# Routing by groups of chunks inside the Mamba stage, with its temporaries and the sums of y in PSUM

## The chip, the cores and the metric

The kernel runs on one core of a Trainium2 chip. The metric is the device time of one execution in microseconds. Before the change the median of 3 runs is 760.5 us (760.46 to 760.76). All rows of the profile come from one more execution, taken with the hardware profiler.

Engines: PE is TensorE (PEld its weight loads), DVE is VectorE, ACT is ScalarE, POOL is GpSimd, SP is SyncE. SBUF is the on-chip memory, PSUM the eight banks that TensorE writes its products to.

## The reference

One block of a sequence model on x of 2 × 2048 tokens × 256, all in fp32:

```python
x = layernorm(x + mamba(x))            # first half
x = layernorm(x + moe(x))              # second half
# mamba(u): zxbcdt = u @ in_proj_w; a 4-tap causal convolution and silu over x, B, C (768 channels)
#   dt = softplus(.. + dt_bias); A = -exp(A_log); 8 heads of 64
#   y = ssd(x*dt, A*dt, B, C) + D*x            a scan over time, state 64 x 128 per head
#   y = y * silu(z); y = y * rsqrt(mean(y**2) + eps) * norm_weight; return y @ out_proj_w
# moe(x): logits = x @ Wr (8 experts); probs = softmax(logits); each token goes to argmax(probs)
#   h = gelu(x @ W1[e] + b1[e]); out = p_max * (h @ W2[e] + b2[e])       256 -> 1024 -> 256
```

## The kernel before, in words

The tokens are cut into 32 chunks of 128 (`NC`), a chunk of either batch in turn. There are three stages, and each engine has its own instruction list written out by hand, with semaphores between them.

**Prologue** (to about 40 us). u is loaded, transposed on TensorE into `uT`, dt of all chunks is computed (VectorE, lines 943 to 964), and `chunk_sums` (L574) forms sums of A over the chunks on TensorE. ScalarE turns them into exponentials (`sums_exp`, L788). L603 and L606 multiply the transposed output projection by the router's weights, so that each chunk's output product also gives 8 columns of router logits; ScalarE copies that product out (L820).

**Mamba stage.** `mamba_steps` runs 32 + `LAG` (5) steps. In step t every engine works on several chunks: TensorE computes the channels of chunk t (L555); for chunk t-1 the segment sums (L651, two halves into banks 5 and 6), transposes (L660, L665), C·B (L666) and z (L672); for chunk t-4 the output product with logits (L620); for chunk t-2 the products of y (L633 within the chunk into bank 5, L636 from the state into bank 6) and of the state (L699); for chunk t-3 the transposes of y (L689). VectorE runs the convolution taps (L990, nine in either half), masks (L1000), decays (L1006, into `em`), xdt (L1014), and the y steps of chunk t-2, interleaved with the residual steps of chunk t-4: y = bank6·e (L1023), logits (L1029), residual (L1032), y = bank5 + y (L1036), statistics (L1041), y = y + xD (L1045), L1048, y = y·zs (L1052), and the state (L1057). `q_yv` counts four y steps per chunk. ScalarE does the last tap (L807), exponentials (L850), copies (L856, L861, L885), silu (L867, L891), the normalised rows x1 (L872) and the sum of squares (L880). GpSimd decays the state (L428), scales x (L434, L437), builds the masked values `ub` (L444), and takes powers of -1/2 (L451 to L464). SyncE loads u again as `u_res` (two buffers, L388) and stores x1 to HBM (L383).

**Routing.** After the last chunk VectorE works on all 32 chunks at once (L1075 to L1161): logits are corrected by the mean, softmax, argmax, prefix sums over 32 chunks in five doublings (L1102), then one-hot matrices of blocks and slots (L1139 to L1146) which TensorE multiplies (L713) into a table of token numbers for 39 blocks of 128 slots. Each operation waits for the one before (`rv`). The experts' last weights are loaded from ScalarE's queue in steps 34 and 35 (L835, L837).

**Blocks.** For each of 39 blocks (`BLOCKS`) of tokens of one expert: GpSimd gathers 128 rows of x1 by the table (L489), TensorE transposes them (L731), VectorE copies the expert's W1 (L1174), TensorE multiplies (L742, then L754), ScalarE does gelu (L915), VectorE the residual and layer norm (L1187 to L1198), and GpSimd scatters the rows to the output (L496).

The functions as they stand:

Of the kernel before, what the change touches and what calls it, by code (L numbers as in the profile page):

```python
# [11 lines left out]
I32 = mybir.dt.int32  # L12
# [16 lines left out]
COLS = BLOCKS + BLOCKS % 2  # L29
AHEAD = 4  # L30
ROWS = 6
KD, KF, KI = D // P, FF // P, DI // P
# [6 lines left out]
CW = N_MASKS * P + COLS + NE + NC + P  # L39
ARENA = 48200  # L40
FILLS = 8
# [4 lines left out]
LAG = 5  # L46
# [10 lines left out]
ROUTE_ONEHOT = 11  # L57


def constants():  # L60
    k, m = np.arange(P)[:, None], np.arange(P)[None, :]
    masks = [k == m, k <= m, k > m, k < m]
    c, rest = np.zeros((P, CW), np.float32), N_MASKS * P
    for n, mask in enumerate(masks):
        c[:, n * P:(n + 1) * P] = mask
    c[:, rest:rest + COLS] = np.arange(COLS)
    c[:, rest + COLS:rest + COLS + NE] = NE - np.arange(NE)
    chunk = np.arange(NC)
    c[:, rest + COLS + NE:CW - P] = (chunk % NB) * L + (chunk // NB) * P + k + 1
    c[:, CW - P:] = np.arange(P)  # L70
    return c
# [8 lines left out]
def on(c):  # L80

    return 0 <= c < NC
# [19 lines left out]
def build(nc, u, in_proj_w, conv_w, conv_b, dt_bias, a_log, d_param, norm_w, out_proj_w,  # L102
          wr, w1, b1, w2, b2, consts, out):
    x1_rows = nc.dram_tensor("x1_rows", [T + 1, D], F32, kind="Internal").ap()
    ctx = ExitStack()
    with ctx:
# [4 lines left out]
        GT = 4  # L111
        values = 3
        one_pass = ctx.enter_context(nc.sbuf_tensor("one_pass", [P, P + max(2 * NH * P, 2 * GT * P + values * NC * COLS)],
                                                    F32R))
        ub = [one_pass[:, n * NH * P:(n + 1) * NH * P].rearrange("p (h l) -> p h l", h=NH) for n in range(2)]
        mask_gt = one_pass[:, one_pass.shape[1] - P:]
        oh_slot = [one_pass[:, n * GT * P:(n + 1) * GT * P].rearrange("p (g s) -> p g s", g=GT) for n in range(2)]
        oh_blk = (one_pass[:, 2 * GT * P:2 * GT * P + values * NC * COLS]
                  .rearrange("p (v c b) -> p v c b", v=values, c=NC))
# [22 lines left out]
        iota_blk = cst[:, N_MASKS * P:N_MASKS * P + COLS]  # L142
        prio = cst[:, N_MASKS * P + COLS:N_MASKS * P + COLS + NE]
        ids1 = cst[:, N_MASKS * P + COLS + NE:CW - P]
        iota_slot = cst[:, CW - P:CW]
        ones = carve(P)
        half_neg = carve(2)
        gelu_touch = carve(1)
# [5 lines left out]
        s_wr = carve(NE)  # L154
# [3 lines left out]
        b1_col = carve(NE, KF)  # L158
        b2_rep = carve(NE, D)
        idx_f = carve(COLS)  # L160
        idx_z = carve(COLS)
        idx_i = carve(COLS).bitcast(I32)
        prob_blk = carve(COLS)
        eb_f = carve(COLS)
        eb_i = carve(COLS).bitcast(I32)
        temp_start = at[0]
        xg = [carve(D) for _ in range(ROWS)]
        yo = [carve(D) for _ in range(4)]
        xgT = [carve(KD, P) for _ in range(2)]
        w1_cur = [carve(KD, FF) for _ in range(2)]  # L170
        b1_cur = [carve(KF) for _ in range(2)]
        hT = [carve(KF, P) for _ in range(2)]
# [3 lines left out]
        assert at[0] <= ARENA  # L176

        at[0] = temp_start
        lt = carve(NC, NE)
        ex = carve(NC, NE)  # L180
        onehot = carve(NC, NE)
        pref = [carve(NC // 2 + NC, NE) for _ in range(2)]
        ends = [carve(NE // 2 + NE) for _ in range(2)]
        small = carve(16, NC)
        PROB_HI = 7
        blk_eq = carve(NC, COLS)
        ge = carve(COLS, NE)
        tiny = carve(16, NE)
# [13 lines left out]
        a_all = carve(NC, NH)  # L202
# [10 lines left out]
        cbm = [carve(P) for _ in range(2)]  # L213
        b_sb = [carve(P) for _ in range(2)]
        ssq = carve(2)
        rms = carve(2)
        bst = [carve(6) for _ in range(2)]
        u_res = [carve(D) for _ in range(2)]
# [14 lines left out]
        junk = carve(DI)  # L233
        assert at[0] <= wtotal, (at[0], wtotal)
        at[0] = em_at
# [5 lines left out]
        dtT = carve(NB, P)  # L241
        assert at[0] <= em_at + 2 * NH * P
# [992 lines left out]
```

## Time and profile before

| | |
|---|---|
| median of 3 runs | 760.5 us |
| the profiled execution, and its span | 761.61 us, 759.8 us |
| mean granted clock of TensorE, share of full speed | 0.952 |
| TensorE busy | 690.8 us (91%), 4946 products |
| VectorE busy | 520.9 us (69%), 1397 instructions |
| ScalarE busy | 431.3 us (57%) |
| GpSimd busy | 429.1 us (56%) |
| L990, the taps on VectorE | 576 of 342 ns, 154.4 us |
| L742 and L754, the experts' products | 148.4 and 141.0 us |

The span runs from the first to the last instruction; the execution's own time is 1.8 us longer. A busy share is a mean over stages of different kinds, so it says little of what one stage waits for. A row of a timeline gives the start, the duration, the engine, the line, what is written and read, the count of instructions merged into it, and in brackets the idle time ahead of it and what ended that.

### The profile page before, as it was taken

What the parts mean: (1) busy time and instruction counts of PE and PEld (TensorE: products, weight loads), DVE (VectorE), ACT (ScalarE), POOL (GpSimd) and SP (SyncE); (2) the same over time, 40 slices, a digit from 0 to 9 for tenths busy, and PEclk for the clock granted to TensorE, in tenths of its full rate; (3) what the DMA queues carried; (4) which work ended last, traced back from release to release, by engine and by line L of the source; (5) the groups of instructions that cost most, each with busy time, mean ns of one, the idle gap of its engine ahead of it and who ended that gap; (6) DMA issues with size and microseconds to landing.
All of it is one profiled execution on the core that took longest, in us unless ns stands there. A gap on an engine that the chain in (4) does not pass through costs nothing.

```text
span 759.8 us, 14803 instructions
## 1 busy us (share of the span) xinstructions
PE 690.8 (91%) x4946; PEld 569.8 (75%) x4946; DVE 520.9 (69%) x1397; ACT 431.3 (57%) x996; POOL 429.1 (56%) x504
## 2 busy tenths in 40 slices
PE   6788999999999999999998146999999999999993
PEld 4565777777777777777765036999999999999993
DVE  2769999999999999999995592444444444444442
ACT  2577888888888888888883102333343343333430
POOL 0056787788778778778784053344454444444422
PEclk9899999999999999999998556999999999999997
DMA  8563010010014000020004601010111101101100
GB/s 270 189 221 119 1 29 29 15 29 28 15 30 139 15 30 28 16 84 29 18 26 143 247 1 42 28 42 29 39 35 33 42 30 42 43 28 37 33 6 0
DMA packets 30667, 42.96 MB, mean 57 GB/s; under 512 B 4637, under 2 KB 25761, under 8 KB 30466
## 3 DMA queue, kind: packets, MB, share of 16 engines
q1 hardware_dynamic: 23186, 27.46, 10.9%
q0 software_dynamic: 3744, 9.31, 4.0%
q10 hardware_dynamic: 3664, 5.24, 2.1%
q8 instruction: 42, 0.69, 0.4%
q14 instruction: 31, 0.25, 0.1%
HBM read 33.61 MB, written 9.31 MB: 56 GB/s over the span
## 4 chain that ended last, share of the span: by engine, by line
PE 80%; DVE 5%; issue 2%; DMA 2%; POOL 1%; ACT 0%; POOLq 0%; DVEq 0%
PE bank L742 19%; PE bank L754 18%; PE bank L555 10%; PE bank L620 7%; PE bank L672 6%; PE bank L633 4%; PE bank L636 4%; PE bank L651 3%; PE bank L699 3%; PE bank L660 2%; PE bank L689 2%; PE bank L731 1%; DMA arena<-in_L_attn_u 1%; PE bank L666 1%; DVE one_pass L1142 1%
## 5 line engine op out<-in xcount | busy, mean ns | idle before, releaser
L990 DVE SCALAR_TENSOR_TENSOR arena<-bank,arena 128x128 f32<-128x128 f32 x576 | 154.4, 342 | 15.1 <-ACT arena L807 14.9
L742 PE MATMUL bank<-arena 128*128 128x128 f32 x1248 | 148.4, 277 | 0.3 <-issue 0.3
L742 PEld LDWEIGHTS bank<-arena 128*128 128x128 f32 x1248 | 145.1, 195 | 0.7 <-issue 0.6
L754 PE MATMUL bank<-arena 128*128 x624 | 141.0, 379 | 0.0
L444 POOL TENSOR_TENSOR one_pass<-arena 128x1024 fp32r<-128x1024 f32 x64 | 120.1, 1898 | 36.5 <-ACT arena L792 36.5
L915 ACT ACTIVATE arena<-bank,arena 128x128 f32<-128x128 f32 x312 | 89.2, 369 | 85.2 <-PE bank L742 85.2
L754 PEld LDWEIGHTS bank<-arena 128*128 128x128 f32 x624 | 115.6, 190 | 14.1
L555 PEld LDWEIGHTS bank<-arena 128*128 128x128 f32 x768 | 94.5, 195 | 18.2 <-issue 14.9
L555 PE MATMUL bank<-arena 128*128 128x131 f32 x768 | 95.3, 281 | 3.2 <-DVE arena L990 3.2
L1187 DVE TENSOR_TENSOR arena<-bank,arena 128x256 f32<-128x256 f32 x39 | 16.6, 425 | 117.3 <-PE bank L754 117.3
L503 POOL TENSOR_SCALAR arena<-arena 128x1 f32<-128x1 f32 x39 | 8.9, 229 | 137.8 <-DVE arena L1196 137.8
L907 ACT COPY arena<-bank 128x256 f32<-128x256 f32 x39 | 14.5, 373 | 124.5 <-PE bank L731 124.5
L807 ACT ACTIVATE arena<-bank,arena 128x128 f32<-128x128 f32 x192 | 70.5, 459 | 4.2 <-PE bank L555 3.9
L620 PEld LDWEIGHTS bank<-arena 128*128 128x128 f32 x256 | 49.4, 194 | 25.4 <-issue 14.5
L620 PE MATMUL bank<-arena 128*128 128x264 f32 x256 | 64.4, 394 | 3.1 <-DVE arena L1032 3.1
L489 POOL DMA_INDIRECT arena<-x_rows,arena x39 | 57.9, 1485 | 11.1 <-issue 8.2
L434 POOL TENSOR_TENSOR arena<-arena 128x512 f32<-128x512 f32 x32 | 33.3, 1042 | 53.5 <-ACT arena L856 53.5
L672 PE MATMUL bank<-arena 128*128 128x512 f32 x128 | 60.3, 593 | 0.0
L1174 DVE COPY arena<-arena 128x2048 f32 x39 | 47.6, 1220 | 11.3 <-PE bank L742 10.2
L496 POOL DMA_INDIRECT out<-arena x39 | 40.8, 1046 | 17.7 <-issue 10.1
L885 ACT COPY arena<-bank 128x512 f32<-128x512 f32 x32 | 18.8, 587 | 44.5 <-PE bank L689 44.5
L633 PEld LDWEIGHTS bank<-arena 128*64 128x64 f32 x1024 | 32.5, 137 | 15.4 <-issue 10.6
(171 smaller groups left out, 1172.2 us busy)
## 6 DMA issues: line engine op xcount, KB each, us to landing
arena<-in_L_ffn_W SPq DMA_DIRECT2D x11, 1024.0 KB, 5.7
arena<-in_L_ffn_W ACTq DMA_DIRECT2D x5, 1024.0 KB, 8.8
arena<-in_L_attn_u SPq DMA_DIRECT2D x16, 256.0 KB, 5.7
arena<-in_L_attn_u SPq DMA_DIRECT2D x32, 128.0 KB, 2.1
x_rows<-arena SPq DMA_DIRECT2D x32, 128.0 KB, 1.7
arena<-in_L_attn_in_proj_w SPq DMA_DIRECT2D x1, 1280.0 KB, 9.7
arena<-in_L_ffn_b SPq DMA_DIRECT2D x1, 1024.0 KB, 4.7
arena<-x_rows,arena POOLq DMA_INDIRECT x39, 3.3
```

The costliest lines, as they stand in the source:

```text
L444: pool.tensor_tensor(ub[part], heads(values_, c, P), masks[:, M_LE, :].unsqueeze(1) .broadcast_to([P, NH, P]), ALU.mult).then_inc(q_ub, 1)
L489: pool.indirect_dma_start(xg[c % ROWS], None, x1_rows[:, :], bass.IndirectOffsetOnAxis(ap=idx_i[:, c:c + 1], axis=0), bounds_check=limit_i ...
L555: mm = pe.matmul(conv_in(m, 0, HALO + P), w_in[:, k, lo:lo + P], u_cols(c, k, 0, HALO + P), start=(k == 0), stop=(k == KD - 1))
L620: mm = pe.matmul(bank[3][:, 0:D + NE], yT[:, k, :], w_out[:, k, :], start=(k == 0), stop=(k == KI - 1))
L633: pe.matmul(bank[5][lo:lo + HD, h * HD:(h + 1) * HD], em[p][:, h, lo:lo + HD], xdt[p][:, h, :], start=True, stop=True)
L672: mm = pe.matmul(bank[2][:, :], u_cols(c, k, HALO, P), w_in[:, k, 0:DI], start=(k == 0), stop=(k == KD - 1))
L742: mm = pe.matmul(bank[(1, 6)[p] + m // 4][:, (m % 4) * P:(m % 4 + 1) * P], w1_cur[p][:, k, m * P:(m + 1) * P], xgT[p][:, k, :], start=(k = ...
L754: mm = pe.matmul(bank[3 + p][:, 0:D], hT[p][:, k, :], w2_sb[:, bass.ds(e, 1), k, :] .rearrange("p o d -> p (o d)"), start=(k == 0), stop=( ...
L807: mm = act.activation(cv[p][:, m, :], conv_in(m, HALO, P), ACT.Identity, bias=cb_sb[:, m:m + 1], scale=cw_sb[:, m, HALO:TAPS])
L915: mm = act.activation(hT[p][:, m, :], bank[(1, 6)[p] + n][:, (m % 4) * P:(m % 4 + 1) * P], ACT.Gelu, bias=b1_cur[p][:, m:m + 1])
L990: dve.scalar_tensor_tensor(out=cv[p][:, m, :], in0=conv_in(m, k, P), scalar=cw_sb[:, m, k:k + 1], in1=cv[p][:, m, :], op0=ALU.mult, op1=AL ...
L1174: dve.tensor_copy(w1_cur[p].rearrange("p k f -> p (k f)"), w1_sb[:, bass.ds(e, 1), :, :] .rearrange("p o k f -> p (o k f)")).then_inc(g_cu ...
```

## The change

The routing is done during the Mamba steps, for groups of chunks: six of 4, three of 2 and two of 1 (`GROUPS`). Three steps behind a group's last chunk VectorE picks the experts (six operations), then adds up the counts (one operation per chunk); one step later TensorE multiplies the one-hot matrix by a mask for the ranks, ScalarE forms the exponentials, and VectorE computes each token's slot (four operations). GpSimd scatters (token number, probability) of each chunk, 8 bytes per token, to an HBM table `slots` with 4096 places per expert; SyncE has filled this table beforehand. The first eight blocks are static: the first 128 slots of expert 0 to 7, which SyncE loads in one transfer. The entries of the other 31 blocks are gathered by GpSimd, one block ahead, by a small block table that VectorE computes during block 0. The stage has 39 steps (`LAG` 7).

The router's weights are centred at the start, which takes the place of the later correction by the mean. `u_res` has six buffers. The y steps keep their sums in bank 6, and no VectorE operation of the stage reads two SBUF tensors. The scaling of the mean square moves from GpSimd to ScalarE. The loads of the last expert weights move to SyncE, behind the fourth row gather. In the prologue chunk_sums(1) moves behind L603.

The diff, cut to its core:

```diff
+GROUPS = [(lo, 4) for lo in range(0, NC - 8, 4)] + [(lo, 2) for lo in range(NC - 8, NC - 2, 2)] + [(NC - 2, 1), (NC - 1, 1)]
+def scatter_steps():   # chunk -> step: lo + n + 5 (or + 4) at the earliest, one per step, two from step 30
+def due(t, after):
+    return [g for g, (lo, n) in enumerate(GROUPS) if lo + n + after == t]
...
 # SyncE
+            sp.wait_ge(s_slots, 16 * NC)
+            mamba_done(sp)
+            sp.dma_start(entries[:, 0:STATIC, :], slots.rearrange("(e s) x -> s e x", e=NE)[0:P, :, :]).then_inc(g_static, 16)
+            sp.wait_ge(g_x[AHEAD - 1], 16)
+            expert_dma(sp, s_late[5], 5, (1,)); expert_dma(sp, s_late[6], 6); expert_dma(sp, s_late[7], 7)
...
 # GpSimd, in a step
-                    pool.tensor_scalar(rms[:, p:p + 1], ssq[:, p:p + 1], 1.0 / DI, EPS, ALU.mult, ALU.add)
+                for c in at_step(scatter_steps(), t):
+                    wait(pool, r_place, PLACE * (group_of(c) + 1))
+                    pool.indirect_dma_start(slots, bass.IndirectOffsetOnAxis(ap=slot_i[:, c:c + 1], axis=0), pairs[:, c, :], ...)
 # GpSimd, in a block
+                if STATIC <= c < BLOCKS:
+                    pool.indirect_dma_start(entries[:, c, :], None, slots, ..idx_i[:, c - STATIC:c - STATIC + 1]..)
...
 # TensorE, prologue
-            chunk_sums(1)
             pe.wait_ge(s_wte, KD)
...             (the products of L603)
             mm.then_inc(s_wx, 1)
+            chunk_sums(1)
 # TensorE, in a step
-                    wait(pe, q_yv, 4 * (c - 1) + 2)          # ahead of the y products
+                    wait(pe, q_yv, 4 * (c - 1) + 4)
-                    wait(pe, q_yv, 4 * (c - 2) + 2)          # ahead of L651
                     for n in range(2):
+                        wait(pe, q_yv, 4 * (c - 2) + 2 + 2 * n)
+                        # last in a step, for the group due four steps behind its last chunk
+                        pe.matmul(ranks, masks[:, M_LT, :], flat(onehot[g % 2][:, 0:n, :]), start=True, stop=False)
+                        pe.matmul(ranks, ones, flat(before[g % 3][:, 0:n, :]), start=False, stop=True).then_inc(r_rank, 1)
...
 # ScalarE, in a step
+                    for j in range(n):
+                        act.activation(ex[:, j, :], lt[:, j, :], ACT.Exp, scale=rstd[:, lo + j:lo + j + 1],
+                                       accum_out=total[:, j:j + 1]).then_inc(r_exp, 1)
+                    act.activation(msq[:, p:p + 1], ssq[:, p:p + 1], ACT.Identity, bias=eps_col, scale=1.0 / DI)
...
 # VectorE
+            dve.tensor_copy(prio_ps, prio).then_inc(s_prio, 1)     # ahead of step 0
+            dve.wait_ge(s_prio, 1)
 # its order in a step (each pick_ and place_ call is one small operation, only where a group is due):
-   bank6*e -> y; logits; u_res; bank5 + y -> y; bn_stats; y + xD -> y; bn_aggr; y * zs -> y; state
+   bank6*e -> bank6; logits; u_res; pick_max; bank5 + xD -> y; pick_gap; bn_stats; pick_first; bank6 + y -> bank6;
+   pick_lowest; bn_aggr; pick_onehot; bank6 * zs -> y; pick_copy; place_rank; state; place_prob; place_slot; place_index
+   # count_before(j): between the first taps of the next step
```

## Rows read from the trace of the kernel before

**Rows 1.** Stretches: from:to length, each engine's busy us (count), clock, DMA share, GB/s

```profile
90.00:400.00 310.00, 308.22 (x2373) 230.16 (x2372) 296.33 (x841) 263.73 (x518) 245.00 (x275) 1.00 0.11 34
424.70:455.80 31.10, 10.71 (x36) 8.60 (x36) 28.04 (x77) 3.11 (x4) 10.61 (x16) 0.50 0.20 67
462.99:751.83 288.84, 285.07 (x1946) 266.82 (x1946) 120.93 (x269) 103.04 (x350) 123.27 (x151) 0.99 0.11 32
```

**Rows 2.** The timeline of one step of the Mamba stage

```profile
237.47 2.42 DVE L990 SCALAR_TENSOR_TENSOR arena<-bank,arena 128x128 f32<-128x128 f32 x9 [0.29 <-ACT arena L807]
...
240.18 1.29 DVE L1006 TENSOR_TENSOR arena<-bank,arena 128x512 f32<-128x512 f32 x2
...
242.21 1.15 PE L633 MATMUL bank<-arena 128*64 128x64 f32 x32
...
244.89 0.59 ACT L885 COPY arena<-bank 128x512 f32<-128x512 f32 x1 [1.42 <-PE bank L689]
...
245.07 0.22 DVE L1029 SCALAR_TENSOR_TENSOR arena<-bank,arena 128x8 f32<-128x8 f32 x1
...
245.20 0.48 DVE L1032 SCALAR_TENSOR_TENSOR arena<-bank,arena 128x256 f32<-128x256 f32 x1
...
247.23 0.69 DVE L1052 TENSOR_TENSOR arena<-arena 128x512 f32<-128x512 f32 x1
...
248.15 1.17 PE L651 MATMUL bank<-one_pass 128*128 128x512 f32 x4
...
248.83 0.87 DVE L990 SCALAR_TENSOR_TENSOR arena<-bank,arena 128x128 f32<-128x128 f32 x3 [0.30 <-ACT arena L807]
```

**Rows 3.** Groups of instructions by line, 90 to 400 us: xcount, busy, mean ns, idle

```profile
L1045 DVE TENSOR_TENSOR arena<-arena 128x512 f32<-128x512 f32 x27 | 18.2, 676 | 0.0
```

**Rows 4.** The timeline of an early step

```profile
64.97 1.53 POOL L428 TENSOR_TENSOR arena<-arena 128x512 f32<-128x512 f32 x1
65.63 1.41 DVE L1052 TENSOR_TENSOR arena<-arena 128x512 f32<-128x512 f32 x1
```

**Rows 5.** The timeline of the prologue's end

```profile
36.48 0.71 PE L582 MATMUL bank<-arena 128*128 128x128 f32 x4
...
37.97 1.95 PE L603 MATMUL bank<-arena 128*128 128x8 f32 x16 [0.55 <-ACT arena L816]
...
38.52 4.95 DVE L990 SCALAR_TENSOR_TENSOR arena<-bank,arena 128x128 f32<-128x128 f32 x18
...
39.77 0.59 PE L606 MATMUL bank<-arena 128*128 128x8 f32 x4
```

**Rows 6.** The timeline of the stage's last steps

```profile
404.08 1.15 PE L633 MATMUL bank<-arena 128*64 128x64 f32 x32
...
404.89 0.69 DVE L1052 TENSOR_TENSOR arena<-arena 128x512 f32<-128x512 f32 x1
...
413.22 0.56 ACT L885 COPY arena<-bank 128x512 f32<-128x512 f32 x1
...
414.78 3.86 PE L620 MATMUL bank<-arena 128*128 128x264 f32 x8 [3.09 <-DVE arena L1032]
...
421.48 0.48 DVE L1032 SCALAR_TENSOR_TENSOR arena<-bank,arena 128x256 f32<-128x256 f32 x1 [2.58 <-DMA arena<-in_L_attn_u]
```

**Rows 7.** The timeline of the routing, small dependent operations

```profile
436.24 0.57 DVE L1116 TENSOR_TENSOR arena<-arena 128x8 f32<-128x8 f32 x3
```

**Rows 8.** The timeline of the blocks' start

```profile
456.37 1.81 POOL L489 DMA_INDIRECT arena<-x_rows,arena  x1 [2.91 <-DVE arena L1161]
...
462.99 6.43 PE L742 MATMUL bank<-arena 128*128 128x128 f32 x32 [0.27 <-issue]
```

**Rows 9.** DMA issues: count, KB each, us from issue to landing

```profile
arena<-in_L_ffn_W ACTq DMA_DIRECT2D x5, 1024.0 KB, 8.8
...
arena<-x_rows,arena POOLq DMA_INDIRECT x39, 3.3
...
arena<-in_L_attn_in_proj_w SPq DMA_DIRECT2D x1, 8.0 KB, 2.5
```

More of the change, by code:

```diff
@@ L45 @@
 SP_STEPS = 19
-LAG = 5
+LAG = 7
 EXPERT = KD * FF + KF * D
@@ L56, with group_of, picks, x1_steps @@
 PARTS = [(0, NC // 2), (NC // 2, NC)]
-ROUTE_ONEHOT = 11
+GROUPS = [(lo, 4) for lo in range(0, NC - 8, 4)] + [(lo, 2) for lo in range(NC - 8, NC - 2, 2)] + [(NC - 2, 1), (NC - 1, 1)]
+GMAX = 4
+PICK, PLACE = 6, 4
+TOP_AT, FIRST_AT, HOT_AT, PRIO_AT = 264, 272, 304, 504
+def group_of(c):
+    return next(g for g, (lo, n) in enumerate(GROUPS) if lo <= c < lo + n)
+def picks(g):
+    return sum(PICK + n for _, n in GROUPS[:g])
+def scatter_steps():
+    steps, in_step = {}, {}
+    for lo, n in GROUPS:
+        for c in range(lo, lo + n):
+            t = lo + n + 4 + (lo + n + 4 <= NC)
+            while in_step.get(t, 0) == (1 if t < NC - 2 else 2):
+                t += 1
+            in_step[t] = in_step.get(t, 0) + 1
+            steps[c] = t
+    return steps
+def x1_steps():
+    return {lo + j: min(lo + n + 4 + j, max(lo + n + 4, NC)) for lo, n in GROUPS for j in range(n)}
+def at_step(steps, t):
+    return [c for c in range(NC) if steps[c] == t]
+def due(t, after):
+    return [g for g, (lo, n) in enumerate(GROUPS) if lo + n + after == t]
 def constants():
@@ L175, in build @@
         rstd2 = [carve(2) for _ in range(2)]
[L176 to L182, printed above, removed]
-        ends = [carve(NE // 2 + NE) for _ in range(2)]
[L184 to L188, printed above, removed]
+        idx_f = carve(COLS)
+        idx_i = carve(COLS).bitcast(I32)
+        eb_f = carve(COLS)
+        eb_i = carve(COLS).bitcast(I32)
+        ge = carve(COLS, NE)
+        sel = carve(COLS, NE)
+        ends = [carve(NE // 2 + NE) for _ in range(2)]
+        tiny = carve(8, NE)
         assert at[0] <= ARENA, at[0]
@@ L618, in out_product @@
                     wait(pe, q_r, 4 * (c - 1) + 2)
+                    if c == 0:
+                        pe.wait_ge(s_prio, 1)
+                    for g in due(t, 4):
+                        wait(pe, r_pick, picks(g + 1))
                     for k in range(KI):
@@ L1168, in bstep @@
+            expert = {}
             def bstep(i):
```

588 lines of the change are left out of this document (338 added, 250 removed).

## The prediction

> **What bounds the kernel now.** I read the table of engines by stretch first. In the long middle of the Mamba stage (90 to 400 us) TensorE is busy 308 of 310 us at full clock and VectorE 296; in the block stage TensorE is busy 285 of 289 us; between them lie 31 us in which VectorE works alone and the granted clock is 0.50 (1.2 GHz) [rows 1]. So there are three stages with three limits: TensorE with VectorE 4% behind it, a serial routing stage, TensorE again. Second, the timeline of one step [rows 2]: the step's first taps (L990) start at 237.47 and again at 248.83, so a step is 11.36 us (11.33 as the mean I use), and VectorE is idle only 0.30 us of it, before those taps. The cushions between the engines are small. L1006 ends at 241.47 and TensorE's L633, which needs it, starts at 242.21: 0.7 us. L1052 ends at 247.92, and the second half of L651 starts at about 248.7: 0.8 us. ScalarE is idle 1.42 us before L885.
>
> **What the change does not touch.** There are still 39 blocks of one length, (751.83 − 462.99)/39 = 7.4 us with the slow first one [rows 1], bound by TensorE. GpSimd gets one more gather (8 bytes per row) for each of 31 blocks: 1.0 to 1.8 us by the nearest row [rows 8], on an engine busy 123 of 289 us [rows 1], so 3.2 becomes 4.5 us of 7.25, and it is issued a block ahead. If that cover were gone each would cost up to 1.8 us, 56 in all. The last five expert loads (5 MB) move behind the fourth row gather; at 8.8 us each [rows 9], no overlap assumed, they need 44 us, with overlap as two in one pair about half; the first is used by block 5, 36 us after block 0. Cost nothing; bound, 8 us once. The block table (25 small operations, some 6 us) lies beside the first gather and the first block. I cost this stage at 0.
>
> **The start: +3.5 us.** chunk_sums(1) moves behind the 16 products of L603. Now its first product starts at 36.48 and the first taps of step 0 at 38.52, 2.04 us later [rows 5]. L603 starts at 37.97 in either order, since it waits for ScalarE's copies, and takes about 1.8; then the sums start at 39.8, and the taps at 41.8. The priorities' copy to PSUM and the wait for it stand in front of the taps: one dependent small operation, 0.2 us [rows 7]. So 42.0 against 38.5. What follows waits for these taps, so nothing hides it (bounds 1.5 to 4). The router's column sums and centring at the very start lie beside the loads: 0 (bounds 0 to 0.5).
>
> **The Mamba steps: +4.5 us.** VectorE gets 14 operations on 8 to 32 columns per group of four chunks: 6 picks, 4 counts, 4 to place. Their price is bounded from both sides: below by the distance of two starts with no dependence, L1029 at 245.07 to L1032 at 245.20, 0.13 us [rows 2]; above by three operations that each wait for the one before, 0.57 for three, 0.2 each with the gaps [rows 7]. They are placed between the long operations, so that only the index copy and perhaps a count wait for their forerunner: I take 0.13, near the first row, and 0.1 for the waits, 1.9 us per group. Idle time takes in 4 × 0.30 = 1.2. The products (`y`) give nothing back: an addition with two SBUF inputs (L1045) takes 0.68 us [rows 3], and those with a PSUM input (L1006) 1.29 for two [rows 2]. That leaves +0.7 per group on VectorE. On TensorE the two rank products of a group (8 to 32 columns) are four records, as L606's, which take 0.59 us with their start [rows 5]; inside the stream a part of that is hidden, and I take 0.4 per group (bounds 0.1 and 0.6); the wait between the halves of L651 costs 0 to 0.1 per step. The two engines' additions lie beside each other, since each drains the other's lag. In the picking step five small operations (0.65) stand ahead of the product with zs, against a cushion of 0.8; in the placing step VectorE is 0.5 to 0.9 late at L1006, against 0.7: 0.2 us shows. Together 0.6 us per group, over 32 steps 8 × 0.57 = 4.5. ScalarE's four exponentials (some 1.3 us per group) and the scaled mean square (0.25 per step) fit in its 1.42 [rows 2] but for about 0.3 in one step of four, which lies under VectorE's lag. Writing the y sums to PSUM has no row with both sides in PSUM on VectorE: I take the same length, bounds 0 and 0.2 us per step.
>
> **A rule that matters here.** At 64.97 and 65.63 a GpSimd product of SBUF tensors and L1052, with two SBUF inputs, overlap; they take 1.53 and 1.41 us [rows 4], where L1052 takes 0.69 in its usual place [rows 2]. The Trainium skill (SBUF — State Buffer, "SBUF: two separate sides") says that such a pair takes turns, each holding the shared ports for its whole instruction. By that rule the trace agrees, and the change removes a collision that in the steady steps hardly happens, so it saves nothing now and only keeps the added work from causing it.
>
> **Routing and the first block: −24.0 us.** The first product of block 0 starts at 462.99 [rows 8]. The new chain to it, from the last steps [rows 6]:
> 1. The y products of chunk 31 now wait for the last y step of chunk 30. L1052 ends at 405.58, so they start at 405.9, not 404.08: +1.8. In ScalarE's order the square of chunk 31 stands behind two normalised chunks, whose group waits for GpSimd, and the mean square: +1.6. yT was ready at 413.78 (L885), is now at 417.2. The 3 us for which L620 and L1032 waited for rows of u are gone, with six buffers.
> 2. L620 of chunk 31: 3.86 us at the low clock, 2.0 at the high one; 3.3 taken: 420.5.
> 3. VectorE: two residual steps 0.8, statistics 0.7, six picks and a count one after another 7 × 0.2: 423.4. Then rank products 0.8 at the low clock and 0.6 for the slots: 424.8.
> 4. GpSimd scatters chunk 30 and then 31, each some 1.0 to 1.8: 0.7 of queue, and 3.3 from issue to landing, as a row gather [rows 9]: 428.8.
> 5. SyncE loads the entries of the eight static blocks, 8 KB in 1024 pieces. An 8 KB load of 256 pieces lands in 2.5 [rows 9]; bounds 2.5 and, four times that, 10; 3.5 taken: 432.3.
> 6. From the issue of the first row gather to the first product 462.99 − 456.37 = 6.6 [rows 8]: 438.9.
> So 439.0, and 24.0 us less. The clock will again be low for the first block, as now.
>
> **The sum.** +3.5 + 4.5 − 24.0 = −16.0. The profiled execution took 761.6 (its span is 759.8), so 745.6; the median of the runs is 1.1 lower, so 744.5.
>
> **The rivals.**
> A. *Every small operation at its full price.* L1029 takes 0.22 but hides 0.09 of it [rows 2]. If none is hidden, 14 × 0.2 + 0.1 − 1.2 = 1.7 per group, 8 × 1.7 = 13.6 instead of 4.5: 753.5. The Trainium skill (VectorE: DVE Perf Modes, "The DRAIN you can't avoid") says that an operation starts only when the pipe is empty, and to count operations, not semaphores; by that rule this is what comes. The starts 0.13 apart speak against it.
> B. *The hand-over is slow.* The static entries at 10 us and the scatters at 1.8 each: +6.5 + 1.5: 752.5. For it: thousands of tiny pieces have no row; against: nothing else moves at that time.
> C. *The steps cost nothing and the chain is 3 us shorter*: 744.5 − 7.5 = 737. For it: VectorE's lag of one step in four may drain fully, and L620 may run at the high clock.
> D. *VectorE becomes the bound of every step* (slower). The gain of the rest is 24.0 − 3.5 = 20.5 us, 0.64 per step; it is eaten once VectorE's added work passes 0.30 + 0.64 = 0.94 us per step. With small operations at 0.22 (3.5 × 0.22 = 0.77) and 0.2 for sums in PSUM that is 0.97; with the loop from the product with zs through L651, the exponentials and L1006 closing late in half of the steps, 0.1 more: 0.77 × 32 = 24.6 in place of 4.5: 764.5. Each end would have to come out at its worst.
> E. *The routing moved but the chain did not shorten*, because the tail of 39 steps stretches by as much: 760.
>
> **How the numbers follow.** Forecast 0.53, A 0.15, B 0.14, C 0.12, D 0.04, E 0.02. The likeliest is 744.5, its own range 739 to 750. The range of 8 in 10 must reach into A, B and C: 736.5 to 754. A change of under 0.2% (1.5 us) could not be told from none: faster 0.95, same 0.01, slower 0.04.
>
> **What would show it.** The first taps of step 0 near 42.0; the period of a step near 11.5 with VectorE's idle under 0.2; L1052's successor at 0.68 and no operation of 1.4; the first product of block 0 about 24 us minus the 8 of the earlier stages, so near 447; then 7.25 per block. Wrong would be: a period at or over 11.8 (A, D), over 6 us from the entries' load to its landing (B), or a block stage with waits for expert weights or entries.

## The result, and the profile after

The changed kernel takes 757.06 us (median of 6 runs, 753.73 to 758.13), against 760.71 us (760.46 to 761.31) for the kernel before on the same chip: 0.9943 of its time, interval 0.9928 to 0.9957. It is 0.6% faster, where 2.1% was forecast, and 757.06 lies above the range that ended at 754. The profiled execution took 757.28 us with a span of 755.4 us, against 761.61 and 759.8.

Four instants cut the span into the prediction's parts: the start of the z product of the fifth chunk (L777 in the changed kernel, L672 before; the first of its four records), that of the last chunk, the first expert product (L839, before L742) and the issue of the last scatter to the output (L580, before L496).

| us | before | after | predicted | measured |
|---|---|---|---|---|
| start to the fifth z product | 91.31 | 94.00 | +3.5 | +2.7 |
| fifth to last z product, 27 steps | 305.44 | 314.94 | +4.5 | +9.5 |
| last z product to first expert product | 66.24 | 47.28 | −24.0 | −19.0 |
| first expert product to last scatter | 289.08 | 288.89 | 0 | −0.2 |
| last scatter to the end of the span | 7.73 | 10.29 | not considered | +2.6 |
| sum | 759.8 | 755.4 | −16.0 | −4.4 |

So three parts are off: the steps by 5.0, the hand-over by 5.0, the end by 2.6, and 0.8 comes back at the start.

The table of engines by stretch, after the change (columns as in [rows 1]):

```profile
90.00:400.00 310.00, 308.66 (x2344) 229.94 (x2343) 300.72 (x922) 271.86 (x584) 230.54 (x212) 1.00 0.10 31
418.00:449.00 31.00, 13.55 (x82) 10.46 (x82) 19.64 (x86) 8.23 (x22) 12.69 (x20) 0.76 0.07 18
456.20:745.10 288.90, 284.90 (x1948) 266.71 (x1946) 126.85 (x269) 103.34 (x350) 166.13 (x183) 0.99 0.16 51
```

Against [rows 1]: in the middle of the Mamba stage VectorE's busy time rose from 296.3 to 300.7 of 310 us, TensorE's stayed, yet fewer products were begun in it (2344 for 2373). The block stage is as long as before, with 43 us more on GpSimd, which stay hidden. The stretch in which VectorE worked alone for 31 us is gone; what stands in its place, the second line, is a chain in which no engine is full.

Two neighbouring steps, one that picks experts and one that places tokens, in the timeline of the changed kernel (columns as in [rows 2]):

```profile
218.50 0.18 DVE L1115 TENSOR_REDUCE arena<-bank 128x4 f32<-128x32 f32 x1
218.60 0.17 DVE L1238 BATCH_NORM_AGGREGATE arena<-arena 128x2 f32<-128x6 f32 x1
218.72 0.20 DVE L1121 TENSOR_TENSOR bank<-bank,arena 128x32 f32<-128x32 f32 x1
218.83 0.68 DVE L1243 TENSOR_TENSOR arena<-bank,arena 128x512 f32<-128x512 f32 x1
...
219.18 1.17 PE L754 MATMUL bank<-one_pass 128*128 128x512 f32 x4
...
219.52 0.68 DVE L1250 TENSOR_TENSOR arena<-bank,arena 128x512 f32<-128x512 f32 x1
...
220.31 0.63 PE L763 MATMUL bank<-arena 128*128 128x128 f32 x4
...
226.64 0.68 DVE L1201 TENSOR_TENSOR arena<-bank,arena 128x512 f32<-128x512 f32 x1
...
226.75 0.60 PE L794 MATMUL bank<-arena 128*128 128x128 f32 x4
227.53 1.10 PE L804 MATMUL bank<-arena 128*128 128x512 f32 x2 [0.19 <-issue]
228.47 0.30 PE L740 MATMUL bank<-arena 128*128 128x32 f32 x2
228.61 0.39 PE L741 MATMUL bank<-arena 128*128 128x32 f32 x2
228.83 2.93 PE L639 MATMUL bank<-arena 128*128 128x131 f32 x24
...
231.59 0.49 DVE L1164 CAST arena<-arena 128x4 int32<-128x4 f32 x1
```

Here one sees what the small operations cost and what they don't. Each lasts 0.17 to 0.20 us, but the next starts 0.10 to 0.12 after it begins: slightly under the lower of the prediction's two prices, not rival A's. And one sees what was missed. TensorE's state product L804 starts at 227.53, though the products ahead of it (L794) end at 227.35 and it usually starts 0.43 behind their start; it has waited for L1201 (xdt), which ends at 227.32. Only then come the four rank records, and only behind these the channels of the next chunk (L639), on which the next step's taps wait.

The picking step has a wait of its own. The transposes of the next chunk (L763) wait for the state operation L1250, in front of which all six picks stand. It ends at 220.20 and L763 starts at 220.31. Counted from the z product ahead of them, L1250 ends at 10.63 and L763 starts at 10.73; in a step without routing these are 9.91 and 10.55. The second half of L754 waits for nothing: L1243 ends at 219.51, and the third of the four products starts at 219.73, at the usual distance from the second.

The distance of successive z products gives each step's length. Before, all but the last are 11.31 to 11.36 us. After, the cycle of four is 11.31, 11.32, 11.53 (picking), 12.19 (placing), so a group of four costs 0.21 + 0.87, about 1.07 us, and not 0.57. Six such groups make 6.4 us; the last three steps, with the small groups, take 11.45, 12.04 and 13.02 for 11.35, 11.32 and 10.81 before, 3.0 us more.

The last steps and the hand-over in the timeline of the changed kernel (they answer to [rows 6] and [rows 8]):

```profile
404.74 0.70 PE L754 MATMUL bank<-one_pass 128*128 128x512 f32 x2 [0.80 <-DVE arena L1224]
...
406.62 1.04 PE L754 MATMUL bank<-one_pass 128*128 128x512 f32 x2 [1.18 <-DVE arena L1243]
...
427.02 3.55 PE L711 MATMUL bank<-arena 128*128 128x264 f32 x8 [3.26 <-DVE arena L1138]
...
432.99 2.03 PE L711 MATMUL bank<-arena 128*128 128x264 f32 x8 [1.47 <-DVE arena L1138]
...
438.81 1.92 POOL L544 DMA_INDIRECT slots<-arena  x1 [0.46 <-DVE arena L1164]
...
439.38 1.23 DVE L1319 COPY arena<-arena 128x2048 f32<-128x2048 f32 x1 [0.61 <-ACT arena L965]
...
440.59 1.22 DVE L1319 COPY arena<-arena 128x2048 f32<-128x2048 f32 x1
441.03 1.62 POOL L544 DMA_INDIRECT slots<-arena  x1 [0.30 <-issue]
...
446.71 0.37 SPq L465 DMA_DIRECT2D arena<-slots  x1
...
451.52 1.06 POOL L574 DMA_INDIRECT arena<-x_rows,arena  x1 [8.87 <-DMA arena<-slots]
...
456.22 1.06 PE L839 MATMUL bank<-arena 128*128 128x128 f32 x4
```

Two things to read in it. The output product L711 waits 3.26 and 1.47 us for L1138, the counts, which are the last to read the picks' temporaries: these lie in bank 3, into which L711 writes. And the two last scatters take 1.92 and 1.62 us to issue while VectorE copies an expert's W1 twice (L1319); then 4.1 us pass until they have landed and SyncE can load the static entries (446.71), and 4.8 more until that load has landed (451.52).

The last row of GpSimd's own queue before and after:

```profile
L106 POOLq DRAIN  x1: 7755/7755/7755, 751.8 to 751.8; - x1
```

```profile
L161 POOLq DRAIN  x1: 10287/10287/10287, 744.9 to 744.9; - x1
```

After its last DMA GpSimd drains, for 7.76 us before and 10.29 after the change (durations in ns). Nothing runs beside it and the span ends with it, so those 2.5 us are paid in full.

### The profile page after: what moved, and what is told of

The parts are those of the page before. It is cut to its first block and busy times, and to the rows that moved or that the text cites. A ratio compares the mean times of both kernels' runs of the same rounds, so it can differ in the third digit from the quotient of the medians.

```text
span 755.4 us, 15002 instructions
## 1 busy us (share of the span) xinstructions
PE 690.7 (91%) x4956; PEld 568.6 (75%) x4956; DVE 519.2 (69%) x1492; ACT 450.3 (60%) x1092; POOL 459.7 (61%) x470
## 5 line engine op out<-in xcount | busy, mean ns | idle before, releaser
L839 PE MATMUL bank<-arena 128*128 128x128 f32 x1248 | 148.2, 277 | 0.0
L839 PEld LDWEIGHTS bank<-arena 128*128 128x128 f32 x1248 | 145.1, 195 | 0.1
L851 PE MATMUL bank<-arena 128*128 (+1 forms) x624 | 141.0, 379 | 0.0
L639 PEld LDWEIGHTS bank<-arena 128*128 128x128 f32 x768 | 94.5, 196 | 17.0 <-issue 14.2
L639 PE MATMUL bank<-arena 128*128 128x131 f32 x768 | 96.2, 282 | 5.6 <-DVE arena L1177 5.6
L711 PEld LDWEIGHTS bank<-arena 128*128 128x128 f32 x256 | 49.1, 193 | 26.9 <-issue 20.0
L711 PE MATMUL bank<-arena 128*128 128x264 f32 x256 | 64.0, 393 | 4.7 <-DVE arena L1138 4.7
L1319 DVE COPY arena<-arena 128x2048 f32 (+1 forms) x39 | 50.2, 1289 | 25.4 <-PE bank L839 14.9
L777 PE MATMUL bank<-arena 128*128 128x512 f32 x128 | 60.9, 598 | 0.0
L574 POOL DMA_INDIRECT arena<-x_rows,arena x39 | 45.3, 1162 | 20.3 <-issue 11.4
L565 POOL DMA_INDIRECT arena<-slots,arena x31 | 52.4, 1690 | 6.1 <-issue 6.1
L580 POOL DMA_INDIRECT out<-arena x39 | 42.1, 1080 | 17.6 <-issue 10.0
## 6 DMA issues: line engine op xcount, KB each, us to landing
arena<-in_L_ffn_b SPq DMA_DIRECT2D x1, 1024.0 KB, 10.4
```

The source lines that it names most:

```text
L565: pool.indirect_dma_start(entries[:, c, :], None, slots, bass.IndirectOffsetOnAxis(ap=idx_i[:, c - STATIC:c - STATIC + 1], axis=0), bounds ...
L574: pool.indirect_dma_start(xg[c % ROWS], None, x1_rows[:, :], entry(c), bounds_check=limit_in, oob_is_err=False).then_inc(g_x[c % ROWS], 16)
L639: mm = pe.matmul(conv_in(m, 0, HALO + P), w_in[:, k, lo:lo + P], u_cols(c, k, 0, HALO + P), start=(k == 0), stop=(k == KD - 1))
L711: mm = pe.matmul(bank[3][:, 0:D + NE], yT[:, k, :], w_out[:, k, :], start=(k == 0), stop=(k == KI - 1))
L777: mm = pe.matmul(bank[2][:, :], u_cols(c, k, HALO, P), w_in[:, k, 0:DI], start=(k == 0), stop=(k == KD - 1))
L839: mm = pe.matmul(bank[(1, 6)[p] + m // 4][:, (m % 4) * P:(m % 4 + 1) * P], w1_cur[p][:, k, m * P:(m + 1) * P], xgT[p][:, k, :], start=(k = ...
```

## The experiments

All medians are set against runs of the kernel before on the same chip. "Parts" are those of the table above.

**The sums back in front of the router's products** (undoes one part):

```diff
+            chunk_sums(1)
             pe.wait_ge(s_wte, KD)
 ...                                # the products L690
-            chunk_sums(1)
 # ScalarE: sums_exp(1) back in front of the copies as well
```

> The changed kernel with the prologue's order of before: chunk_sums(1) and its exponentials ahead of the products of L690. If the later first taps (41.45 against 38.52 us) are passed on whole, they come back to about 38.7 and the time falls by 2.7 us, to 754.4. The rival, that the early steps wait for something else anyway (the expert loads, four in a row from 22.9 us), expects first taps earlier but the fifth step where it was, and 757 us.

Measured: 754.97 us (750.16 to 755.61), ratio 0.9894 (0.9858 to 0.9929); the first taps at 39.23 instead of 41.45. Steps, hand-over, blocks and end stay within 0.3 us. The prologue's end in the changed kernel, then in this one:

```profile
35.43 1.03 PE L684 MATMUL bank<-arena 128*128 128x128 f32 x8
...
39.61 0.69 PE L671 MATMUL bank<-arena 128*128 128x128 f32 x4
...
41.45 2.68 DVE L1177 SCALAR_TENSOR_TENSOR arena<-bank,arena 128x128 f32<-128x128 f32 x10
```

```profile
36.12 1.03 PE L684 MATMUL bank<-arena 128*128 128x128 f32 x8
...
36.99 0.61 PE L671 MATMUL bank<-arena 128*128 128x128 f32 x4
...
39.23 4.74 DVE L1176 SCALAR_TENSOR_TENSOR arena<-bank,arena 128x128 f32<-128x128 f32 x18
```

As in [rows 5], the taps come some 2 us behind the sums' first product, wherever that stands. The 2.2 us between the two first taps are less than the order costs, because in this kernel the prologue ahead of it ran 0.7 later: L684, the products in front of the reordered part, starts at 36.12 and not at 35.43. From the start of these products to the first taps it is 6.02 to 6.03 us in the seven profiles with the changed order, 3.11 to 3.12 in the three with this order, and 2.92 to 2.94 in the three of the kernel before and its variants (there the products are L595). So the order costs 2.9 us, and 0.2 more is left for the priorities' copy, which stands in front of the taps in either case. L684 itself starts at 33.68 to 35.82 in the seven profiles and at 36.12 to 36.30 in the three; whether the order has a part in that isn't shown.

**The y sums in SBUF again**, with the routing still in the steps:

```diff
-                    dve.tensor_tensor(off_chunk, off_chunk, heads(e_all, c), ALU.mult)
+                    dve.tensor_tensor(y[p], off_chunk, heads(e_all, c), ALU.mult)
-                    (bank 5 + xD -> y;  bank 6 + y -> bank 6;  bank 6 * zs -> y)
+                    (bank 5 + y -> y;   y + xD -> y;           y * zs -> y)
```

> The changed kernel with the y steps' operands of before: sums in SBUF, two additions or products of two SBUF inputs per step, all waits of TensorE as they are. Theory A (the PSUM sums protect the steps): VectorE's lag moves L1243 and L1234 against GpSimd's products, some wait 0.7 us as L1052 did once before, and the Mamba steps grow by 5 to 20 us in all. Theory B (the collision hardly happens, as in the steps of before): the steps keep 11.33 and 1.07 us per group, and the time stays within 1 us of 757.

Measured: 765.46 us (764.63 to 770.08), ratio 1.007 (1.004 to 1.0101): slower than the kernel before. The 27 steps take 324.20 us instead of 314.94, with steps of 12.6, 12.1, 11.5 and 12.2, and the hand-over is unchanged (46.95). Groups by line, 90 to 400 us, in this kernel:

```profile
L1235 DVE TENSOR_TENSOR arena<-arena 128x512 f32<-128x512 f32 x26 | 32.0, 1232 | 0.0
L1164 DVE CAST arena<-arena 128x4 int32<-128x4 f32 x6 | 6.1, 1024 | 0.2
```

and of the changed kernel:

```profile
L1243 DVE TENSOR_TENSOR arena<-bank,arena 128x512 f32<-128x512 f32 x27 | 18.6, 689 | 0.0
L1234 DVE TENSOR_TENSOR bank<-bank,arena 128x512 f32<-128x512 f32 x27 | 18.5, 684 | 0.0
L1209 DVE TENSOR_TENSOR bank<-bank,arena 128x512 f32<-128x512 f32 x26 | 18.1, 697 | 2.2 <-PE bank L727 1.6
L1164 DVE CAST arena<-arena 128x4 int32<-128x4 f32 x6 | 2.7, 444 | 0.2
```

The addition with two SBUF inputs (L1235), 676 ns in the kernel before [rows 3], takes 1232 once the routing has shifted GpSimd's work in time: in the two steps ahead of the picking step GpSimd's decay of the state (L502), a product of two SBUF tensors, starts 8.8 and 8.2 us after the z product, and before the change (L428) 10.4, when the additions were over. One case in the timeline of this kernel:

```profile
245.68 1.89 DVE L1235 TENSOR_TENSOR arena<-arena 128x512 f32<-128x512 f32 x1
245.95 1.05 POOL L502 TENSOR_TENSOR arena<-arena 128x512 f32<-128x512 f32 x1
```

So the PSUM sums gain nothing against the steps of before, and save 9.3 us of what the rest of the change would otherwise have cost. With both sides in PSUM the operation takes as long as with one (684 and 697 against 689). The Trainium skill (SBUF — State Buffer, "SBUF: two separate sides") says that a VectorE operation with two SBUF inputs and a GpSimd operation that reads SBUF exclude each other for a whole instruction; this trace agrees: 245.68 + 1.89 ends 0.57 after GpSimd's product does, nearly the addition's own 0.68. The addition's record starts 0.27 ahead of the product's, while GpSimd still issues a scatter (244.86 to 245.92), so the two starts alone don't say which came first.

**xdt ahead of the second taps:**

```diff
-                if on(t):
-                    taps(t, par, 1)
                 ...                                # xdt, L1201
+                if on(t):
+                    taps(t, par, 1)
```

> The changed kernel with xdt (L1201) ahead of the second half of the taps. Theory A: 0.35 of the 1.07 us that a group costs is L804 waiting for L1201, which reads the bank that L804 writes; with xdt 2.4 us earlier this goes, six to eight times, and the Mamba steps fall by 2 to 3 us, to 754.5. Theory B: VectorE's whole lag is what counts; then the wait reappears at another product and the time stays at 757.

Measured: 754.01 us (751.72 to 756.42), ratio 0.9912 (0.9879 to 0.9946). The placing step falls from 12.19 to 11.77, and the other three of a cycle stay (11.31, 11.32, 11.53); all 27 take 311.65, 3.3 less. TensorE in the placing step of this kernel:

```profile
225.54 0.60 PE L794 MATMUL bank<-arena 128*128 128x128 f32 x4
225.97 1.02 PE L804 MATMUL bank<-arena 128*128 128x512 f32 x2
```

L804 now starts 0.43 behind L794, against 0.78 before the edit; with the longer record of the delayed product that makes the 0.42 us that each group of four gains. Six groups give 2.5 of the 3.3 us, the last three steps the other 0.8. The picking step stays at 11.53, as its wait is another.

**The rank products twice:**

```diff
                         pe.matmul(ranks, masks[:, M_LT, :], flat(onehot[g % 2][:, 0:n, :]), start=True, stop=False)
+                        pe.matmul(ranks, ones, flat(before[g % 3][:, 0:n, :]), start=False, stop=True)
+                        pe.matmul(ranks, masks[:, M_LT, :], flat(onehot[g % 2][:, 0:n, :]), start=True, stop=False)
                         pe.matmul(ranks, ones, flat(before[g % 3][:, 0:n, :]), start=False, stop=True)
```

> The changed kernel with each group's two rank products done twice. Theory A: TensorE sets the pace of a group's placing step, and its two products with the lost prefetch are 0.4 to 0.5 of the 1.07 us a group costs; doubling adds 0.3 to 0.45 us to that step and 2.5 to 3.5 us from the fifth z product to the last. Theory B: VectorE's lag sets it and the products lie beside; then the step stays at 12.19 us.

Measured: 756.86 us (2 runs), ratio 0.9942 (0.9923 to 0.9961): in the whole time nothing stands out, but the step tells: 12.63 instead of 12.19, in each cycle, and 317.60 for the 27 steps instead of 314.94. The four added records in the timeline:

```profile
228.67 0.30 PE L740 MATMUL bank<-arena 128*128 128x32 f32 x2
228.81 0.39 PE L741 MATMUL bank<-arena 128*128 128x32 f32 x2
229.03 0.39 PE L742 MATMUL bank<-arena 128*128 128x32 f32 x2
229.26 0.39 PE L743 MATMUL bank<-arena 128*128 128x32 f32 x2
229.48 2.93 PE L639 MATMUL bank<-arena 128*128 128x131 f32 x24
```

The second pair costs 0.45 of the step, its full time in TensorE's stream. Taking the first pair to cost as much, a group's 1.07 is 0.42 (xdt) + 0.45 (ranks) + 0.2 (the picks in front of L1250, in the picking step), and these come one behind the other. The first two are shown by an edit each, the 0.2 is read from the trace alone.

**The W1 copies after the slots have landed:**

```diff
+                        dve.wait_ge(s_slots, 16 * NC)          # ahead of the first W1 copy only
```

> The changed kernel, in which VectorE's first copy of expert weights waits for all slot scatters to have landed. Theory A: the last two scatters take 1.92 and 1.62 us of GpSimd instead of 1.0 because two copies from SBUF to SBUF (L1319, 1.23 us each) run at that time; without them the scatters take 1.0 each, the last lands 1.5 us earlier and the first product comes 1.5 us earlier: 755.5. The copies, the second one and the table then lie beside the entries' load and the gather. Theory B: the scatters are slow by themselves behind an idle GpSimd; they keep 1.9 and 1.6 and nothing changes or the copies' delay costs up to 1 us.

Measured: 754.6 us (751.59 to 755.89), ratio 0.9922 (0.9902 to 0.9943); the hand-over 44.14 instead of 47.28, 3.1 less. Its timeline:

```profile
435.21 1.09 POOL L544 DMA_INDIRECT slots<-arena  x1 [0.46 <-DVE arena L1164]
436.61 0.97 POOL L544 DMA_INDIRECT slots<-arena  x1 [0.30 <-issue]
441.15 0.37 SPq L465 DMA_DIRECT2D arena<-slots  x1
...
445.96 1.06 POOL L574 DMA_INDIRECT arena<-x_rows,arena  x1 [8.38 <-DMA arena<-slots]
```

From the first of the two scatters to the load it is 5.94 us, against 7.90 (438.81 to 446.71) with the copies beside them, 2.0 less. But the changed kernel's profile is the longest of its kind: in the seven profiles with the copies beside the scatters this stretch takes 7.06 to 7.90 us, 7.42 as a mean, and in the three without 5.94 to 6.27, 6.08 as a mean. So the copies cost about 1.3 us, near the 1.5 that was expected. The other 1.1 us lies ahead of the scatters, which start 28.7 us after the last z product instead of 29.9; there the edit changes nothing, and the eight products of one L711 took 2.89 us instead of 3.55, so I read it as TensorE's clock in a stretch where it is low at times (0.76 as a mean above). In the five other profiles that keep the last picks in PSUM they start at 29.8 to 30.9. The Trainium skill (SBUF — State Buffer, "SBUF: two separate sides") says that GpSimd cannot write a DMA's descriptors while VectorE runs an fp32 copy from SBUF to SBUF; by that rule the trace agrees: 1.92 and 1.62 us to issue beside the copies, 1.09 and 0.97 without.

**The picks of the last groups with temporaries in SBUF:**

```diff
+IN_SBUF = 8
+            first_of = lambda g: first_sb if g >= IN_SBUF else first_ps     # and so for top, hot, prio
...
-                        wait(pe, r_pick, picks(g + 1))                    # ahead of L711
+                        wait(pe, r_pick, picks(min(g + 1, IN_SBUF)))
```

> The changed kernel, in which the picks of the last three groups (chunks 28 to 31) keep their temporaries in SBUF, and the output product no longer waits for those picks. Theory A: the output products of chunks 30 and 31 start 3.3 and 1.5 us late (L711 waits for L1138), since product and temporaries share bank 3; without that the first product of block 0 comes 3 to 4 us earlier and the time falls to 753.5. Theory B: the squares and the scatters on ScalarE and GpSimd are as late as the picks; then most of it is waited for elsewhere and under 1.5 us comes off.

Measured: 754.54 us (754.25 to 754.75), ratio 0.991 (0.9895 to 0.9926); the hand-over 44.94, 2.3 less. The wait for bank 3 cost 2.3 us, less than the 3 to 4 expected. Chunk 31's yT is ready 20.6 us after the last z product instead of 22.8; 20.5 was predicted.

**More indirect gathers in the kernel before.** For 31 of the 39 blocks GpSimd issues one more gather, whose rows nobody uses:

```diff
+                if 8 <= c < BLOCKS:
+                    wait(pool, g_more, 16 * (c - 8))
+                    pool.indirect_dma_start(zrow, None, x1_rows[:, :], ..idx_i[:, c:c + 1]..).then_inc(g_more, 16)
```

> The kernel before with 31 more gathers of 128 rows in the block stage, into a tile nobody reads, one per block from the ninth. Between the last scatter's issue and the end of the span lie 7.7 us before and 10.3 us in the changed kernel and its variants, where GpSimd's last drain takes 7.8 and 10.3 us. Theory A: this drain grows with the number of indirect transfers issued (78 before, 141 changed: 0.04 us each), so 109 of them end 1.25 us later, at 9.0 us. Theory B: it grows with the number of semaphores or with the transfers in the Mamba stage; then it stays at 7.7. The block period should stay 7.25 in either case.

Measured: 763.55 us (761.5 to 763.78), ratio 1.0027 (1.0013 to 1.0041), span 762.0. The row of GpSimd's last drain:

```profile
L106 POOLq DRAIN  x1: 10287/10287/10287, 751.5 to 751.5; - x1
```

The same 10287 ns as in the changed kernel, with none of the routing changed. Four more gathers instead of 31 (35 ≤ c < BLOCKS):

> The kernel before with 4 more row gathers instead of 31 (82 indirect transfers; 82 x 48 = 3936 software descriptors, where before has 3744, 31 more have 5232 and the changed kernel 5760). GpSimd's last drain took exactly 7.755 us before and 10.287 us in every other kernel. Theory A: it has two levels, and the count of descriptors decides between them (somewhere between 3744 and 5232); with 3936 it most likely stays at 7.755. Theory B: the added kind of transfer or its semaphore decides; then it is 10.287.

Measured: 761.48 us (759.61 to 763.55), ratio 1.0008 (0.9995 to 1.0021), span 758.0, and

```profile
L106 POOLq DRAIN  x1: 8082/8082/8082, 749.7 to 749.7; - x1
```

Neither expectation had this: 7.755 by the one, 10.287 by the other, and 9.0 for the 31 gathers. The three points lie on one line: 78 indirect transfers in the block stage give 7.755, 82 give 8.082, 109 give 10.287, so (8.082 − 7.755)/4 = 0.082 and (10.287 − 7.755)/31 = 0.082 us for each. The changed kernel issues 109 in the block stage (31 entries, 39 gathers, 39 scatters) and 32 scatters before it; it drains for as long as the kernel with 109 and no others, so the 32 scatters, done 300 us before the end, don't count. Why, and what the drain does, the traces don't show.

**Four of the edits together** (sums first, xdt early, copies late, last picks in SBUF):

> The changed kernel with four edits together: prologue order of before, xdt ahead of the second taps, first weight copies behind the last scatter, and the last three groups' temporaries in SBUF. If the four gains are of separate places and add up, they are 2.2 (start) + 3.3 (steps) + 3.1 (hand-over) + 3 (tail) = 11.6 us below the changed kernel's 757, so 745.5. The rival, that the tail's and the copies' gains overlap because both end in the same last scatters, expects 748 to 749.

Measured: 747.82 us (747.08 to 748.07), ratio 0.982 (0.9806 to 0.9834). The first taps are at 39.42, the 27 steps take 311.62, the hand-over 43.06. The copies and the tail gave 3.1 and 2.3 each alone and 4.2 together: not additive, as a good part of the 3.1 wasn't the copies' (above). Its last scatter and the load of the static entries in the timeline:

```profile
432.76 0.97 POOL L547 DMA_INDIRECT slots<-arena  x1 [0.30 <-issue]
437.63 0.37 SPq L468 DMA_DIRECT2D arena<-slots  x1
```

**And the last y sums in SBUF.** For the last three chunks, where TensorE waits for VectorE (the rows at 404.74 and 406.62), the y steps go through SBUF, so that the products of y and the second half of L754 wait for two y steps instead of four:

```diff
+Y_SBUF = NC - 3
-                    wait(pe, q_yv, 4 * (c - 1) + 4)
+                    wait(pe, q_yv, 4 * (c - 1) + (2 if c - 1 >= Y_SBUF else 4))
-                        wait(pe, q_yv, 4 * (c - 2) + 2 + 2 * n)
+                        wait(pe, q_yv, 4 * (c - 2) + 2 + (0 if c - 2 >= Y_SBUF else 2 * n))
```

> The four edits together, and in addition the y steps of chunks 29 to 31 with their sums in SBUF, as before the change, so that TensorE waits for the second y step only. Theory A: in the last steps the sums in PSUM cost waits that the long steps hide: the second half of L754 1.2 us and L724 of chunk 31 1.4 us; with them gone the first product of block 0 comes 1.5 to 2.6 us earlier, and the time is 745.5 to 746.5. Theory B: the last chunks' path goes over the group's power on GpSimd and the copy of yT on ScalarE; then under 0.5 us comes off, and two-input operations against GpSimd may cost as much: 748.

Measured: 744.64 us (744.04 to 746.39), ratio 0.9786 (0.9769 to 0.9803). This is the fastest version, 2.1% under the kernel before. In its trace the first expert product comes at 446.39 instead of 447.13: the edit itself is worth 0.7 us, where 1.5 to 2.6 were expected. It doesn't shorten the stage's last step (12.58 us, 12.50 without it): the second half of L754 no longer waits, but the transposes behind it then wait 1.45 us, so the wait has only moved. The blocks took 287.53 us against 288.87, but between the other kernels of this study, which don't differ there, this part runs from 287.8 to 289.1, so the rest of the 3.2 us between the two medians isn't put down to the edit.

**The changed kernel once more**, to see what a second profile of it gives:

> The changed kernel once more, unedited, beside the kernel with five edits on the same chip. 757 us, between 753.7 and 758.2 as its runs so far; the spread comes from the prologue's loads, if the first taps of this profile stand elsewhere than at 41.45 us.

Measured: 756.55 us (753.42 to 757.44), ratio 0.9932 (0.9913 to 0.9951). Parts 93.70, 315.05, 47.47, 288.69 and 10.29: steps, hand-over and end repeat within 0.2 us. What moves between runs is largely the start: the first taps lay between 39.70 and 41.84 in the kernels that keep the changed order, and L684 with them, always 6.0 ahead. A gain of 2 us in the start can therefore not be read from one profile's first taps; the distance from L684 carries it.

## Why the prediction was wrong

**The start, +3.5, measured +2.7.** The mechanism is as predicted; the first taps come at 41.45 where 42.0 was forecast, since the sums start at 39.6 and not 39.8, and the taps follow them in 1.84 and not in 2.04 + 0.2. The other 0.2 came back in the first steps. Counted from L684 the change itself costs 3.1 us (2.9 for the order, 0.2 for the priorities, as predicted); 0.2 of luck is in the 2.9 between the first taps, as L684 started that much earlier than L595 before.

**The Mamba steps, +4.5, measured +9.5.** Of its terms, the price of a small operation was right, even on the high side: 0.10 to 0.12 between starts, 0.13 taken. The 0.4 for the rank products was right (0.45). VectorE's lag in the placing step was even overrated: 0.43 us at L1193 (L1006 before), where 0.5 to 0.9 was forecast. The step that failed is "the two engines' additions lie beside each other" with "0.2 us shows". The prediction held two cushions against this lag, L1006 to the y products and L1052 to L651, and in the groups of four both held. It left out two others. The smaller is from xdt (L1014, now L1201) to the state product (L699, now L804): 0.28 us from end to start before, and 0.21 even when TensorE waits for it, so that it takes in under 0.1. VectorE's lag comes out there first, at 0.42 a group, and because the rank products and the next channels stand behind the state product in TensorE's queue, the two delays follow one another. The other is from the state operation (L1057, now L1250) to the transposes (L660, now L763), which had 0.64 us from end to start and now has the picks' 0.72 against it: 0.2 in the picking step. Together 1.07 a group instead of 0.57, over six groups 3.0 us.

The other 2 us are the last three steps, which were priced like the others and took 3.0 more, 2.2 of it in the last one. There TensorE has less of its own work and waits for y steps of VectorE (0.80 and 1.18 in the rows). Behind these waits the granted clock is 0.5 (1.2 GHz) from 406.9 to 410.3 us, and from the first transpose to the z product it takes 1.49 us where it took 0.79, so 0.7 is the clock's. A part of VectorE's lag comes from one small operation: the conversion of the slots (L1164) at 394.18 takes 1.64 us beside a GpSimd product. In the kernel with the y sums in SBUF the same conversion takes 0.17 us, and its last step 11.88 us instead of 13.03; as the two kernels differ in more than that, how much of the 2 us is this operation's is not shown.

That the products of y in PSUM give nothing back against the kernel before held; that they only keep the added work from colliding held too, and at 9.3 us this is what keeps the change from being slower than before.

**The hand-over, −24.0, measured −19.0.** Item by item, counted from the last z product:

| item, us after the last z product | predicted | measured |
|---|---|---|
| yT of chunk 31 ready | 20.5 | 22.9 |
| its output product done | 23.8 | 26.1 |
| last slots computed | 28.1 | 29.8 |
| last scatter landed | 32.1 | 37.8 |
| static entries loaded | 35.6 | 42.6 |
| first expert product | 42.3 | 47.3 |

Item 1 looked at the y steps and at ScalarE's order, and not at bank 3, which the picks now share with the output product: +2.4, of which the picks in SBUF gave back 2.2 (2.3 in the whole hand-over). Items 2 and 3 held within 0.6 together. Item 4 failed most: 8.0 us instead of 4.0. The runs put 1.3 of it down to the W1 copies beside the scatters as a mean, 2.0 in this profile; the second issue comes 1.4 behind the first, not 0.7; and even undisturbed it is 4.5 us from the second issue to the load (436.61 to 441.15), where a row gather's 3.3 [rows 9] had been taken. Item 5 was 4.8 instead of 3.5, inside its bounds. Item 6 was 4.7 instead of 6.6. The first gather of before was issued in 1.81 us [rows 8] and the second in 1.66, beside the W1 copies; now they take 1.06 and 1.01, which is 1.4 of the 1.9 us given back.

**The blocks, 0, measured −0.2.** Right, with 109 indirect transfers for 78: their issue is hidden. **The end**, not considered, costs 2.6 us, 31 × 0.082 of it in the drain.

**The rivals.** 757.06 lies between A (753.5) and E (760), but neither's mechanism is there. A counted each small operation at its full length. The Trainium skill (VectorE: DVE Perf Modes, "The DRAIN you can't avoid") says that an operation starts only when the pipe is empty, and in the same place that one that isn't held starts earlier; here independent operations start 0.10 us after the start of one that lasts 0.18, so the trace agrees with the second. B had one of the right places and half of the size: scatters issued in 1.92 and 1.62, as its 1.8, but a load of 4.8 and not 10. D's and C's premises didn't come: the steps cost 0.35 each as a mean and not D's 0.77, and neither the steps nor the hand-over came out at C's price. E is refuted, as the hand-over did shorten by 19.

## What to carry to other kernels

Before work is added to a nearly full engine, list every consumer that another engine's queue has behind each of its results, with the distance between end and start, and take the smallest: the delay appears there, and it adds to whatever stands behind it in that queue. When temporaries move to a PSUM bank, ask who else writes that bank, above all where the stage runs out of other work. And when DMAs are added to hide a table, look at three things beside their issue: what VectorE copies at that time, how long tiny transfers take to land, and how long the issuing engine drains at the end.

## What the runs showed of the hardware

- GpSimd's last drain grew by 0.082 us for each indirect transfer issued in the block stage (7.755 us at 78, 8.082 at 82, 10.287 at 109), and not for 32 issued before it.
- From the start of a scatter of 128 entries of 8 bytes to the load that waits for it it is 4.5 and 4.9 us (436.61 to 441.15, 432.76 to 437.63), and 4.8 more until the gather that waits for that load of 8 KB in 8-byte pieces begins (446.71 to 451.52; the load lands 3.9 after its issue); a gather of 128 rows of 1 KB lands in 3.3 [rows 9].
- A conversion of 128x4 from SBUF to SBUF (L1164), with one SBUF input, takes 0.17 us when GpSimd is idle (138.66) and 444 ns as a mean in the steps, and 1024 ns in the kernel whose y sums are in SBUF. The one at 231.59 ends at 232.08, 0.03 after GpSimd's product (230.99 to 232.05): it, too, waits for GpSimd, though VectorE's tensor_tensor operations with one SBUF input keep their length in the steps (681 to 697 ns).
